# Attention drain reordered, last feed-forward merged into the context attention's stage, and key scaling moved off VectorE

## What was changed

Three places are changed. In the slot attention's last units, the layer norm's turns of a batch come one unit later, the last batch's norm goes into the cross attention's stage and its arithmetic to GpSimd, queries and keys of the cross attention are interleaved in another order, and six of its value projections are put into the last unit. `k_scale` becomes a ScalarE multiplication by the row's factor and a GpSimd multiplication by the weight row, in place of one VectorE instruction, and the later batches' key and value work gets other positions. The feed-forward loses its own stage: its steps have positions counted from the end of the context attention's last unit, VectorE and GpSimd split the weights before that end, and its operands lie in key slots that come free. It has four banks for the hidden blocks in place of six. The diff is cut to its core.

```diff
-            return stage in (2, 5) and i < NT - TB or stage == 4
+            return stage in (2, 5) and i < NT - TB or stage == 1 and i >= NT - TB or stage == 4
...
-                if n // B == GROUPS - 1:
-                    yield from norm_steps(1, n % B)
+                if n // B == GROUPS - 1 and n % B < B - 1:
+                    yield from list(norm_steps(1, n % B))[:-TB]
...
+                    yield "k_norm", 0
                 if m == GSA_UNITS + 1:
-                    yield from queries(0)
-                    yield "k_norm", 0
-                    yield from xa_keys(0)
+                    q_steps, k_steps = list(queries(0)), list(xa_keys(0))
+                    yield from q_steps[:TB + 1]
+                    yield from k_steps[:8]
+                    yield from q_steps[TB + 1:]
+                    yield from k_steps[8:]
...
+                if GSA_UNITS - B <= m - 3 < GSA_UNITS - 1:
+                    yield from list(norm_steps(1, (m - 3) % B))[-TB:]
...
-                yield from weave(main, list(xa_early(m)))
+                if m < GSA_UNITS + 2:
+                    yield from weave(main, list(xa_early(m)))
+                else:
+                    yield main[0]
+                    yield from (("xv", 0, n) for n in range(XV_EARLY))
+                    yield from main[1:]
...
-                        yield from spread(steps[:-len(turns)], *((m + 8.3, m + 9) if self.masked else (m + 4, m + 8.7)))
+                        rows = [s for s in steps if s[0] != "norm_turn"]
+                        at = (m + 4, m + 8.7) if not self.masked else (m + 8.3, m + 9) if turns else (m + 2.5, m + 2.9)
+                        yield from spread(rows, *at)
...
-            first_values = spread(values(0), -30, -20)
-            parts = [first_values, list(XA.flow()), [(whole_unit, ("later", 0))]]
+            last_norm = list(norm_steps(1, B - 1))
+            first_values = spread(list(values(0))[XV_EARLY:], -30, -20)
+            parts = [first_values, spread(last_norm[:-TB], -15, -14), spread(last_norm[-TB:], 4, 5), list(XA.flow()), [(whole_unit, ("later", 0))]]
             for b in range(1, B):
                 first = (b - 1) * UNITS * whole_unit
-                at = first if b == 1 else first - 10
-                parts += [spread(keys(b), at + 1, at + 8), spread(xa_keys(b), at + 9, at + 24), spread(queries(b), at, at + 8)]
-                parts += [spread(values(b), at + 23, at + 36), [(at + 27, ("load", UNITS * b))]]
+                at, end = (first, 19) if b == 1 else (first - 10, 24)
+                parts += [spread(keys(b), at + 1, at + 7), spread(xa_keys(b), at + 8, at + end), spread(queries(b), at, at + 7)]
+                parts += [spread(values(b), at + end, at + 36), [(at + end + 3, ("load", UNITS * b))]]
...
+            elif kind == "k_scale":
+                m_, = rest
+                rows = xa_tiles[m_][1]
+                q.wait_ge(k_root, n)
+                e.activation(kk[0:rows, m_, :], kk[0:rows, m_, :], ACT.Identity, scale=k_sr[0:rows, m_:m_ + 1]).then_inc(*k_evened(n, m_))
...
                 q.wait_ge(k_ss_taken, n)
-                rsqrt(q, e, k_sr[:], k_sv[:], k_st[:])
-            elif kind == "k_scale":
-                m_, = rest
-                q.wait_ge(dve_own)
-                q.wait_ge(xq_in, "xa")
-                for (r0, r1, s, _, _) in xa_tiles[m_][2]:
-                    m = e.scalar_tensor_tensor(kk[r0:r1, m_, :], kk[r0:r1, m_, :], k_sr[r0:r1, m_:m_ + 1], nk[s][r0:r1], ALU.mult, ALU.mult)
-                m.then_inc(*k_scaled(n, m_))
+                rsqrt(q, e, k_sr[:], k_sv[:], k_st[:], k_root(n))
             elif kind in ("q_turn", "k_turn"):
                 p0, p1, _, r, src = xa_split(step, places, work)
                 if places[1][1]:
                     q.wait_ge(*places[1][1])
-                split_dve(q, ("xa", *step), p0, p1, r, src)
+                q.wait_ge(rounded, "xa", *step)
+                e.tensor_tensor(r, src, p0, ALU.subtract).then_inc(*rest_ready("xa", *step))
+                q.wait_ge(rest_ready, "xa", *step)
...
+            elif step[0] == "k_scale":
+                n, m_ = step[1:]
+                q.wait_ge(xq_in, "xa")
+                q.wait_ge(k_evened, n, m_)
+                k0, rows, uses, _ = xa_tiles[m_]
+                by = nk_mixed if len(uses) == 2 else nk[uses[0][2]]
+                q.e.tensor_tensor(kk[0:rows, m_, :], kk[0:rows, m_, :], by[0:rows], ALU.mult).then_inc(*k_scaled(n, m_))
...
-            yield from norm_steps(5, b)
+            if b < B - 1:
+                yield from norm_steps(5, b)
...
+        def ffn_steps(end):
+
+            norms = list(norm_steps(5, B - 1))
+            steps = [(-14.5, ("split_w", 0)), (-11.5, ("split_w", 1)), (-8, ("split_h", 0))]
+            steps += [(-13 + 2 * i, ("split_d", i)) for i in range(I1C)]
+            steps += [(p, ("hidden", 0, i)) for i, p in enumerate((1, 3, 5, 6, 7, 8))]
+            steps += spread(norms[:-TB], 4, 4.5) + [(9, norms[-2]), (9.2, norms[-1]), (9.5, ("split_h", 1))]
+            steps += [(10 + n, ("down", 0, n)) for n in range(BANK // P)]
+            steps += [(p, ("hidden", 1, i)) for i, p in enumerate((11.5, 12.5, 14, 15, 16, 17))]
+            steps += spread((("down", 1, n) for n in range(BANK // P)), 20, 21)
+            return [(end + p, s) for p, s in steps]
+
...
+        ca_work, ffn_hidden = Ring(3), Ring(4)
+        down_added, ffn_hs_hi = sig("ffn_down_added"), [sig(f"ffn_h_hi{i}") for i in range(2)]
+        ffn_hidden.freed = [(exp_ready, "ca", B * UNITS * CA.nk - 2 + i // 2) for i in range(4)]
...
-        def ffn_steps():
-            yield "split_w", 0
-            yield "split_h", 0
-            yield "split_w", 1
-            for half in range(2):
-                for i in range(I1C):
-                    yield "hidden", half, i
-                    if half == 0:
-                        yield "split_d", i
-                        if i == 1:
-                            yield "split_h", 1
-                for n in range(BANK // P):
-                    yield "down", half, n
-
...
-        ffn_hidden, ffn_y = Ring(6), Ring(2)
...
+        fws = [slot_view(i, 2 * DC * INTER1).rearrange("p (s c n) -> p s c n", s=2, c=DC) for i in range(2)]
+        fhs = [slot_view(2, 2 * DC * BANK).rearrange("p (s c n) -> p s c n", s=2, c=DC), sb("h_split", [P, 2, DC, BANK])]
...
+        def ffn_dve(q, step, places):
+            e = q.e
+            kind, n, *rest = step
+            if kind == "split_w":
+                w, ws = ((fwg, fws[0]), (fwu, fws[1]))[n]
+                q.wait_ge(fw_in, "ffn")
+                q.wait_ge(sc_mm, "ca", LAST_UNITS[n])
+                e.tensor_copy(ws[:, 0].bitcast(F32R), w[:]).then_inc(*gu_hi("ffn", n))
+                q.wait_ge(gu_hi, "ffn", n)
+                e.tensor_tensor(ws[:, 1].bitcast(F32R), w[:], ws[:, 0], ALU.subtract).then_inc(*gu_lo("ffn", n))
+            elif kind == "split_h":
+                cols = slice(n * BANK, (n + 1) * BANK)
+                if n == 0:
+                    q.wait_ge(sc_mm, "ca", LAST_UNITS[2])
+                    q.wait_ge(hT_ready, "norm_turn", 5, BANK // P - 1)
+                    e.tensor_copy(fhs[0][:, 0].bitcast(F32R), hT[:, :, cols]).then_inc(*ffn_hs_hi[n]("ffn"))
+                q.wait_ge(ffn_hs_hi[n], "ffn")
+                e.tensor_tensor(fhs[n][:, 1].bitcast(F32R), hT[:, :, cols], fhs[n][:, 0], ALU.subtract).then_inc(*hs_lo("ffn", n))
...
-                  (da_pe, da_act, da_dve, da_pool, da_sp), (ca_pe, ca_act, ca_dve, ca_pool, ca_sp),
-                  (ffn_pe, ffn_act, ffn_dve, lambda q: None, ffn_sp)]
+                  (da_pe, da_act, da_dve, da_pool, da_sp), (ca_pe, ca_act, ca_dve, ca_pool, ca_sp)]
```

More of the change, by code:

```diff
@@ L283, in boundary, with rsqrt @@
                 q.e.wait_ge(stage_done.count.sem, 5 * (n + 1))
-        def rsqrt(q, e, y, v, t):
+        def rsqrt(q, e, y, v, t, done=()):
             q.wait_ge(dve_own)
             e.tensor_scalar(y.bitcast(I32), v.bitcast(I32), -0.5, float(magic), ALU.mult, ALU.add).then_inc(*dve_own())
-            for _ in range(3):
+            for last in (False, False, True):
                 q.wait_ge(dve_own)
@@ L294, in rsqrt @@
                 q.wait_ge(dve_own)
-                e.scalar_tensor_tensor(y, t, 1.5, y, ALU.add, ALU.mult).then_inc(*dve_own())
+                e.scalar_tensor_tensor(y, t, 1.5, y, ALU.add, ALU.mult).then_inc(*(done if last and done else dve_own()))
         def rsqrt_pool(q, y, v, t):
@@ L2666, in ca_pe @@
                     da_out_pe(q, step, bank[5 + j])
+                elif kind in FFN:
+                    ffn_pe(q, step, places)
                 else:
@@ L2686, in ca_act @@
                     ca_q_act(q, n)
+                elif kind in FFN:
+                    ffn_act(q, step, places)
                 else:
@@ L2703, in ca_dve @@
                         CA.clear(q, [2 + rest[0]])
+                elif kind in FFN:
```

(69 more changed lines are left out.)

155 lines of the change are left out of this document (54 added, 101 removed).

## The computation

```
h = layernorm(x)
L0: x += slot_attention(h)         # 16 heads, 64 slots, rope, gated, causal
    x += cross_attention(h, ctx)   # q, k = rms_norm(linear) * weight; 1344 text keys
                                   # and 257 image keys, with weights of their own
    x += moe(h)                    # 8 experts, top 2, and a base expert
L1: x += differential_attention(h)
    x += causal_context_attention(h, ctx)   # 16 heads, no projections
    x += down @ (silu(gate @ h) * (up @ h))   # inner width 704
```

## Where the time went without the edit

| what | us |
|---|---|
| median time of three runs | 1992.92 |
| the profiled execution's own time | 1990.72 |
| its span | 1989.0 |
| PE busy over the span | 1760.2 (88%) |
| DVE busy | 1298.6 (65%) |
| PE busy in 1880-1900 | 18.50 |
| PE busy in 1900-1920 | 8.75 |
| PE busy in 1920-1940 / 1940-1960 / 1960-1980 | 17.65 / 16.46 / 17.45 |
| PE busy in the last 9.00 | 5.79 |
| DVE busy in 1880-1900 / 1900-1920 / 1920-1940 | 5.41 / 8.21 / 13.29 |
| PE / DVE busy in 820-840 | 17.38 / 17.45 |
| PE / DVE busy in 840-860 | 16.78 / 17.91 |
| PE / DVE busy in 960-980 | 16.32 / 17.43 |

### One profiled run, no edit

How to read it: one execution, slowest core, us unless ns; L and a number is a source line. 1 busy time by engine, 2 the same in 40 slices (tenths; PEclk the granted TensorE clock), 3 DMA queues, 4 the chain that set the end, 5 groups by cost and what they waited for, 6 DMA issues and landing times.

```text
span 1989.0 us, 32701 instructions
## 1 busy us (share of the span) xinstructions
PE 1760.2 (88%) x12374; PEld 1139.9 (57%) x12374; DVE 1298.6 (65%) x2924; ACT 845.0 (42%) x1363; POOL 507.4 (26%) x864
## 2 busy tenths in 40 slices
PE   5999999999767879899899978997987899999977
PEld 4898888888655435455454445664454444444446
DVE  6767576766466777877878442444346677888743
ACT  2343434333331345545556712442232456666651
POOL 5443534443121020210301021441111223331200
PEclk9999999999978889999999978998898899999988
DMA  3000000010007268244363064554703157556000
GB/s 117 22 12 12 23 32 12 22 64 3 16 9 157 46 134 144 38 109 71 69 109 52 2 246 149 199 182 106 134 1 54 28 72 145 76 96 81 5 1 21
DMA packets 91397, 142.67 MB, mean 72 GB/s; under 512 B 14549, under 2 KB 59737, under 8 KB 91242
## 3 DMA queue, kind: packets, MB, share of 16 engines
q1 hardware_dynamic: 86842, 127.72, 30.5%
q10 hardware_dynamic: 2528, 7.74, 1.2%
q0 software_dynamic: 1872, 5.13, 0.7%
HBM read 109.62 MB, written 32.03 MB: 71 GB/s over the span
## 4 chain that ended last, share of the span: by engine, by line
PE 67%; DVE 19%; issue 5%; ACT 4%; POOL 2%; SPq 1%; DMA 1%; another core or an unknown queue 1%; POOLq 0%; DVEq 0%; ACTq 0%
PE bank L1220 9%; PE bank L1180 8%; PE bank L1199 7%; PE bank L1922 5%; PE bank L1527 5%; PE bank L1813 3%; PE bank L765 3%; DVE xa_part_max L1293 3%; PE bank L1815 3%; PE bank L1814 3%; PE bank L1941 3%; PE bank L2382 2%; PE bank L2367 2%; PE bank L730 1%; DVE da_neg L2501 1%
## 5 line engine op out<-in xcount | busy, mean ns | idle before, releaser
L1293 DVE TENSOR_REDUCE xa_part_max<-bank 128x1 f32<-128x448 f32 (+1 forms) x512 | 271.0, 568 | 39.9 <-PE bank L1180 37.0
L1254 ACT ACTIVATE xa_e<-bank 128x1024 f32<-128x1024 f32 (+1 forms) x208 | 212.4, 1021 | 151.9 <-PE bank L1199 150.4
L1254 ACT ACTIVATE ca_e<-bank 128x1024 f32<-128x1024 f32 (+2 forms) x208 | 196.3, 956 | 92.7 <-PE bank L1199 91.7
L1293 DVE TENSOR_REDUCE shared<-bank 128x1 f32<-128x400 f32 (+1 forms) x384 | 206.8, 570 | 39.9 <-PE bank L1180 36.3
L1180 PE MATMUL bank<-xa_kst,xa_qst 122*128 122x448 bf16 (+1 forms) x512 | 165.2, 353 | 27.8 <-DVE xa_part_max L1293 13.1
L1220 PE MATMUL bank<-xa_e,xa_vaug 128*17 128x256 f32 (+2 forms) x1792 | 142.7, 385 | 1.6 <-ACT xa_e L1254 0.6
L1220 PE MATMUL bank<-ca_e,ca_vaug 128*17 128x256 f32 (+2 forms) x1664 | 125.6, 374 | 2.0 <-ACT ca_e L1254 1.4
L1199 PE MATMUL bank<-xa_qst,xa_kst 128*128 128x256 bf16 (+1 forms) x832 | 126.8, 275 | 0.0
L1180 PE MATMUL bank<-ca_kst,ca_qst 125*128 125x400 bf16 (+2 forms) x384 | 118.2, 341 | 7.5 <-issue 3.5
L969 POOL TENSOR_TENSOR gsa_qk<-gsa_qk,gsa_rot 128x512 f32<-128x512 f32 x64 | 81.8, 1279 | 159.3 <-DVE gsa_rot L885 159.3
L1527 PE MATMUL bank<-xa_wkv,shared 128*128 128x256 f32 (+1 forms) x448 | 119.8, 397 | 2.6 <-DVE xa_part_max L1293 1.8
(11 more groups left out here) (382 smaller groups left out, 4079.9 us busy)
## 6 DMA issues: line engine op xcount, KB each, us to landing
xa_kst<-xa_k_parts SPq DMA_DIRECT2D x96, 200.1 KB, 7.9
ca_kst<-ca_k_parts SPq DMA_DIRECT2D x96, 200.1 KB, 7.9
xa_k_parts<-xa_parts SPq DMA_DIRECT2D x8, 1200.8 KB, 6.0
ca_k_parts<-moe_ctx_parts SPq DMA_DIRECT2D x8, 1200.8 KB
moe_gu<-in_expert_gate_up SPq DMA_DIRECT2D x8, 1024.0 KB
shared<-in_ctxT_split ACTq DMA_DIRECT2D x4, 1601.0 KB, 7.6
moe_ctxT<-in_ctxT SPq DMA_DIRECT2D x8, 800.5 KB, 8.3
ca_cv<-in_ctx SPq DMA_DIRECT2D x4, 1536.0 KB
```

What stands on the lines that cost most here:

```text
L1254: e.activation(self.e[m % 3][0:rows, :, first:T], banks[m % 2][0:rows].rearrange("p a (h t) -> p (a h) t", t=T)[:, :, first:T], ACT.Exp, s ...
L1293: e.tensor_reduce(top, work[:, 0:hi - lo], AX.X, ALU.max).then_inc(*reduced(t, *step))
```

## On the chip

The edit saved 1.7% of the run time.

The changed kernel took 1957.07 us (median of four runs, 1953.26 to 1960.92) against 1990.82 us for the kernel before in the same comparison: a ratio of 0.9829, with a 95% interval of 0.9801 to 0.9857, so it is faster by 28 to 40 us.

A forecast was written before the change was run, and what follows sets the result against it. The prediction took TensorE, 88% busy, to set the pace in most of the program, with gains only where it waits: 1993 - 17 - 12 - 6 = 1958 us, range 1938 to 1977.

The forecast's parts named there:

- The end: End of the program: splitting weights and input during the last attention unit starts the hidden products at about 1900; -17 us.
- The last exponential was put at 1899.3 us: End of the context attention: last exponential ends at 1899.3, first feed-forward product runs at 1918.8; some 19 us off the path.
- The products themselves keep their length: Feed-forward from 1920 on: TensorE was busy 57.35 of 69 us, so its products would take as long as before.
- 2 us given back for a crowded VectorE: Feed-forward: the last batch's finish, norm and add share VectorE with the first hidden blocks, costing 2 us.
- VectorE is only 5.41 of 20 us busy: Context attention's last unit: VectorE, busy 5.41 of 20 us, can split the weights and the first half's input there.
- The drain: Slot attention's drain: later turns, last norm on GpSimd and six early value projections recover about half the idle time; -12 us.
- three empty windows: Slot attention's drain: TensorE did 0.14, 1.78 and 1.09 us of work in three 5 us windows; 12 us idle.
- The key scaling: Cross attention's later batches: VectorE loses 56 instructions, 27 us in all, 20 of them there; it limits only partly; -6 us.
- VectorE was fuller than TensorE in some windows: Cross attention's later batches: VectorE busy 17.4 to 17.9 of 20 us, TensorE 16.3 to 17.4, so VectorE limits in part.
- The way to the other side: Cross attention and merged feed-forward: late key scaling and crowded VectorE eat the gains, about 2005 us; chance of slower 0.03.

## Afterwards

### Why the total was right, and which steps were not

The main cause of the 34 us is that TensorE stood still in two stretches and now has work in them. In the traces, some 15 us come from the end of the program, where the feed-forward joined the context attention's last unit, and some 17 us from the drain of the slot attention. In the drain, the order in which roots, keys, queries and values follow each other is the larger part (11.7 us without the scaling's move) and the scaling off VectorE the smaller (5.0 us). The prediction said 1958 us with 1938 to 1977; measured were 1957.07. The total came closer than its terms did, and in part by luck.

**The end, forecast at -17 us: the size came near, the account of it did not.** The trace has 19.8 us less from the last exponential of the context attention to the end, and 4.5 us more in the attention before it, 15.3 us net; eight other kernels whose feed-forward is merged the same way have 11.8 to 15.5 us net. With the merged feed-forward alone, the kernel took 1980.0 us against 1990.0, ratio 0.9946 (0.9919 to 0.9972), and 11.9 us net in its trace. Three steps in it failed.
- The last exponential was put at 1899.3 us, from a row of the chain of waits, and the 8.0 us behind it were read as drain and stage start. The chain had gone over to GpSimd, whose idle time these 8.0 us are, while TensorE still worked on the attention; the tile's row has the last exponential starting at 1905.0. From there to the first feed-forward product it was 13.8 us and not 19.5, and this shrank to 1.6. So 12.2 us came off there. TensorE's waits in it were 5.90 us for the norm and 4.02 for the split of the feed-forward's input.
- "The products themselves keep their length", with 2 us given back for a crowded VectorE, failed the other way. From the first feed-forward product to the end it was 70.1 us before and 62.6 after. Some 4 us of this are waiting (11.6 us before, 7.5 after): a wait of 5.89 us in front of the first down product, which ended on the last split of its weights, became one of 2.12 us further on, now that these are split earlier. The rest is TensorE's clock. Before, TensorE did 1.12 and 1.17 us of work in the two 5 us stretches from 1910 to 1920, at a granted clock of 0.50 (1.2 GHz), and the mean to the end was 0.85; in the changed kernel's trace it stayed at 1.00 (2.4 GHz). This part is luck of the trace to some extent: with the same 7.5 us of waiting, the same matmuls took 55.0 us in three kernels, 56.5 in six and 59.5 in one, at mean clocks of 1.00, 0.97 and 0.92.
- "VectorE is only 5.41 of 20 us busy" was taken to mean that weight splits there are free. They kept nothing on VectorE waiting, but they held GpSimd up: four operations on 8 columns took 0.79, 1.59, 0.73 and 1.59 us beside splits of 0.89 and 1.63 us, and TensorE waited 3.16 us for the last of them. The granted clock then fell to 0.68 for the next 5 us, and the context attention took 4.5 us more. With one wait that starts the splits after those four, they took 0.19 to 0.20 us again, the clock stayed at 1.00 around them and the context attention took 346.6 us, against 347.3 before the change and 351.8 with it. The Trainium skill, "SBUF — State Buffer", section "Who interferes with whom", says that GpSimd's only port pair is the one it shares with VectorE, that the sharing is an exclusive lock, and that a VectorE copy in a two-port mode contends for it, as does a VectorE operation with two SBUF inputs when the GpSimd instruction reads SBUF. By that rule a short GpSimd operation can end only with the VectorE instruction that it overlaps, and the trace agrees: each of the four ended within 0.06 us of the split beside it, the longest with 1.59 us beside 1.63.

**The drain, forecast at -12 us: -16.7 us, mostly by a part that was not named.** The prediction read three empty windows as waits for roots of norms and named later turns, the last norm on GpSimd and early value projections to fill them. The windows did stand behind roots on VectorE: 5.01 us behind the slot output's root, 3.21 us behind the layer norm's, 8.22 us behind the slot output's and the queries' in a row. What failed is the remedy, since later turns touch only the layer norm's. The drain is counted from VectorE's 26th gate product of the slot attention's 32 to the cross attention's first exponential; it took 182.1 us before, 165.4 after the change, and in that time TensorE waited 45.5 and 32.0 us. Putting each part back alone, read from one trace each, lengthened it by:
- 11.6 us for the order of the first batch's key root, queries, query root and key scalings (7.4 us more of waiting);
- 5.2 us for the six value projections, which fill a wait of 5.3 us for GpSimd (4.3 us);
- 5.0 us for the scaling, which on VectorE stands in the same list as the splits of the keys (4.2 us);
- 2.7 us for the last batch's norm (0.8 us);
- 1.7 us for the later turns of the other three batches (2.7 us).

They add to 26.2 and not to 16.7: the parts overlap, so a wait that comes back may replace another. The drain of unchanged code took 182.1, 184.9 and 184.4 us in three traces, with 45.1 to 45.5 us of waiting, so the last two parts are small but not ranked by their distances. What the prediction named first, the turns, is one of these two; the key order it didn't name at all. Why the key order is worth so much is read from the traces: the roots of the slot output and of the queries, and shortly after them that of the keys, stood on VectorE's list in this order, TensorE waited 8.2 us in front of the queries' turns, and the first key turn came 101 us after the 26th gate product in place of 85.

**The key scaling, forecast at -6 us in the cross attention: not seen there against the kernel before.** The stage went from 481.1 to 483.5 us, and six other kernels with the scaling moved and most of the new drain lie at 479.9 to 481.8. What the move is worth depends on the rest. Added to the merged feed-forward in the old order, it took the median from 1980.0 to 1974.6 us (a difference of the means of 4.9 us, 95% interval of some 0 to 9.5), of which the traces show 1.5 us in the stage and 0.5 in the drain. Taken out of the new order it cost more: the kernel took 1969.8 us against 1957.1, the drain 5.0 us more, and the stage 488.2 us. So it pays mainly together with the rest of the change. That VectorE was fuller than TensorE in some windows (17.9 against 16.8 of 20 us) did not show that its 0.48 us instructions stood in TensorE's way.

**The way to the other side, about 2005 us, did not come about.** It had the keys come late through ScalarE and GpSimd and TensorE wait for them. In the drain there is one such wait of 4.04 us for GpSimd's scaling, and with the scaling on VectorE the same turn waited 7.31 us.

So the sum held better than its terms, and that is luck: against the traces, they were 2 us too much at the end, 5 too little in the drain and 6 or more too much for the scaling in its stage. The two unchanged stretches that differed between the two traces, by +6.7 and -6.9 us, cancel.

### What to carry to other kernels

Idle time of TensorE in a drain is filled best by order: look up, for each wait, which instruction it ends on and what held that one up in its own engine's list, and ask what else TensorE could have had ahead of it in its list, rather than counting small instructions in the window. An engine that is idle on the page is not free for long copies when its neighbour has four short operations in a row on the critical path; one wait that places the copies behind them gave 5 us of the context attention back. When parts of a change are tried one at a time, measure from a mark that all kernels share, since absolute times carry the scatter of everything ahead of the mark, and count TensorE's waiting beside the distance: in the first 480 us, unchanged code, it repeated within 1 us where the distance moved by 9.

### What the runs showed of the hardware

- Code that was the same in all eleven kernels took 478.5 to 487.4 us up to the same instruction, in single executions of one core. TensorE waited 50.4 to 51.4 us in it each time; the rest is its busy time, 427.2 us at a mean granted clock of 0.99 and 436.9 at 0.97. In one pair of traces the clock was 0.91 in one and 1.00 in the other in 40 to 60, and again in 320 to 340. Differences under some 10 us between two profiled executions are not to be read without marks.
- A wait of TensorE was often followed by a lower granted clock, but not in every trace. After 1.29 us of work in 1870 to 1875 it was 0.68 in the next 5 us; with the wait gone it stayed at 1.00. At the program's end, where all ten kernels with the merged feed-forward wait alike, it stayed at 1.00 in three, and the others lost 1.5 to 4.5 us by it.
- GpSimd's operations beside VectorE's took up to eight times as long as alone (0.20 to 1.59 us for 8 columns), and so did larger ones in part: a 256-column subtraction took 0.73 us alone and 1.99 us beside a VectorE split of 1.70 us.
- It goes the other way too. In the changed kernel's drain, four VectorE steps of the queries' root on 2 columns, 0.16 us each alone, took 0.63, 0.97, 0.65 and 0.66 us while GpSimd multiplied keys and slot outputs, and each ended within 0.05 us of the GpSimd operation beside it. Together that is 2.3 us more on that root, some 1.5 us of it beside key scalings, which the change moved to GpSimd:

```profile
572.31 1.04 POOL L997 TENSOR_TENSOR gsa_og<-gsa_og,gsa_rr 128x512 f32<-128x512 f32 x1
572.40 0.97 DVE L295 SCALAR_TENSOR_TENSOR xa_q_sr<-xa_q_st,xa_q_sr 128x2 f32<-128x2 f32 x1
```

- In the expert stage of the kernel before, ScalarE stood 8.7 and 4.4 us with no releaser that the profile shows; after, 3.0 us. That stretch of unchanged code scattered from 404 to 417 us over the runs. What ended those waits stays open.
